# Attention scores straight from the node rows, weights loaded and folded a stage earlier, edge counts a stage later

## What was changed

The score of target node i and source node j in head h is a sum of a term of i, a term of j and a constant. The changed kernel folds `w_s` with each half of `a_w` into 512 x 8 matrices (`c.fold`), and the biases into one constant for each head (`c.offset`), on VectorE in `gcn` behind `find_places`. The 11 weight transfers move to the start of `gcn`. Their memory, `c.early`, is that of `w_mlp`, which is no longer read by then; in the attention loop `prob_t` and `head` lie in it.

In the preparation, TensorE starts with the transposes. Then it computes the rows (8 matmuls: fold as the stationary matrix, 512 columns of `x_t` moving), the columns (32 matmuls: a tile of `x_t` stationary, 8 columns of fold moving), and then `wx`. ScalarE copies the rows out, and SyncE stores and broadcasts them from there. VectorE adds the constant to the columns in PSUM. GpSimd's products, VectorE's reductions and the last transpose are gone. The ring of logarithm tiles is 3 deep (it was 2).

The counting of edges (64 matmuls) moves to the node stage: on TensorE between the transposes and the wait for `loaded`, into the PSUM bank that the second half of `p0` uses; ScalarE copies the numbers out, and TensorE waits for this copy (`numbers_out`) before it computes `p0`.

```diff
@@ -570,11 +570,35 @@
+def gat_inputs(c):
+
+    stack = c.early_stack
+    c.early = sbuf(c, "early_weights", [P, LAYERS * FB * D], F32, stack)
+    c.w_mlp = c.early[:].rearrange("p (l f o) -> p l f o", l=LAYERS, f=FB)
+    c.w_s = c.early[:, 0:FB * D].rearrange("p (f h d) -> p f h d", f=FB, d=DH)
...
+    c.offset = c.early[:, at + HEADS:at + 2 * HEADS]
+    c.fold = c.early[:, at + 2 * HEADS:at + (2 + 2 * FB) * HEADS].rearrange("p (n f h) -> p n f h", n=2, f=FB)
+    c.gat_in = stack.enter_context(c.nc.semaphore("gat_inputs_loaded"))
+    c.gat_inputs_in = 16 * (HEADS + 3)
+def load_gat_inputs(c, sp):
+
+    for h in range(HEADS):
+        sp.dma_start(c.w_s[:, :, h, :], c.ins["L1_gnn_Ws"][h].rearrange("(f p) d -> p f d", p=P)).then_inc(c.gat_in, 16)
+    sp.dma_start(c.w_b, c.ins["L1_gnn_Wb"].rearrange("h d -> (h d)").partition_broadcast(P)).then_inc(c.gat_in, 16)
+    sp.dma_start(c.a_w, c.ins["L1_gnn_a_w"].partition_broadcast(P)).then_inc(c.gat_in, 16)
+    sp.dma_start(c.a_b, c.ins["L1_gnn_a_b"].partition_broadcast(P)).then_inc(c.gat_in, 16)
...
-    c.w_mlp = sbuf(c, "w_mlp", [P, LAYERS, FB, D], F32, stack)
@@ -679,6 +703,21 @@
+        def fold_scores(dve, known):
+
+            dve.wait_ge(c.gat_in, c.gat_inputs_in)
+            each = h[:].rearrange("p f (h d) -> p f h d", d=DH)
+            for n in (1, 0):
+                known(nc.vector.tensor_tensor(
+                    each, c.w_s, c.a_w[:, :, n * DH:n * DH + DH].unsqueeze(1).to_broadcast([P, FB, HEADS, DH]),
+                    ALU.mult))
+                known(nc.vector.tensor_reduce(c.fold[:, n, :, :], each, AX, ALU.add))
+            both = each[:, 0, :, :]
+            known(nc.vector.tensor_tensor(both, c.a_w[:, :, 0:DH], c.a_w[:, :, DH:], ALU.add))
+            known(nc.vector.tensor_tensor(both, both, c.w_b.rearrange("p (h d) -> p h d", d=DH), ALU.mult))
+            known(nc.vector.tensor_reduce(c.offset, both, AX, ALU.add))
+            known(nc.vector.tensor_tensor(c.offset, c.offset, c.a_b, ALU.add))
+            @block.sync
+            def _(sp):
+                load_gat_inputs(c, sp)
+                sp.wait_ge(c.gat_in, c.gat_inputs_in)
                 find_places(dve, known)
+                fold_scores(dve, known)
...
-    s_rows = c.nc.dram_tensor("s_rows", [HEADS * NB, P], F32, kind="Internal").ap()
+    s_rows = c.nc.dram_tensor("s_rows", [HEADS, N], F32, kind="Internal").ap()
-            prod = sb("prod", [P, 2, 2, D])
-            atleast = sb("atleast", [P, 2, NB, P])
-            row_sb = sb("row_sb", [P, P])
+            atleast = sb("atleast", [P, AHEAD, NB, P])
+            s_row = sb("s_row", [HEADS, N])
...
             def _(sp):
...
-                sp.wait_ge(s_taken, 1)
-                sp.dma_start(s_rows, row_sb[0:HEADS * NB, :]).then_inc(s_stored, 16)
+                sp.wait_ge(rows_taken, 1)
+                sp.dma_start(s_rows, s_row[:]).then_inc(s_stored, 16)
                 sp.wait_ge(s_stored, 16)
                 for h in range(HEADS):
-                    row = s_rows[h * NB:(h + 1) * NB, :].rearrange("b n -> (b n)")
-                    sp.dma_start(s_all[:, h, :], row.partition_broadcast(P)).then_inc(s_arrived[h], 16)
-            all_loaded = 16 * (HEADS + 3)
+                    sp.dma_start(s_all[:, h, :], s_rows[h, :].partition_broadcast(P)).then_inc(s_arrived[h], 16)
-                def number(b0, b1):
-                    for b in range(b0, b1):
-                        for k in range(NB):
-                            last = nc.tensor.matmul(number_ps[:, b:b + 1], counts(c, k, b), c.ones[:, 0:1],
-                                                    start=(k == 0), stop=(k == NB - 1))
-                    last.then_inc(numbers_ready, 1)
-
-                number(0, NB // 2)
                 pe.wait_ge(turned_out, NB)
-                pe.wait_ge(loaded, all_loaded)
+                for half in range(2):
+                    for f in range(FB):
+                        last = nc.tensor.matmul(row_ps[:, half, :], c.fold[:, 1, f, :],
+                                                x_t[:, f, half * D:half * D + D], start=(f == 0), stop=(f == FB - 1))
+                last.then_inc(rows_ready, 1)
+                for b in range(NB):
+                    for f in range(FB):
+                        last = nc.tensor.matmul(col_ps[:, b, :], x_t[:, f, b * P:b * P + P], c.fold[:, 0, f, :],
+                                                start=(f == 0), stop=(f == FB - 1))
+                last.then_inc(cols_ready, 1)
...
-                number(NB // 2, NB)
-                pe.wait_ge(wx_out, NB)
-                pe.wait_ge(reduced, 2 * NB)
-                nc.tensor.transpose(ps[0][0:HEADS * NB, 0, :], s_i[:].rearrange("p h b -> p (h b)"), c.ident[:]) \
-                    .then_inc(s_turned, 1)
-
+                act.wait_ge(rows_ready, 1)
+                nc.scalar.copy(s_row[:], row_ps[:].rearrange("h n i -> h (n i)")).then_inc(rows_taken, 1)
...
-                act.wait_ge(numbers_ready, 2)
-                nc.scalar.copy(c.numbers[:], number_ps[:]).then_inc(numbers_out, 1)
-                act.wait_ge(s_turned, 1)
-                nc.scalar.copy(row_sb[0:HEADS * NB, :], ps[0][0:HEADS * NB, 0, :]).then_inc(s_taken, 1)
-                pool.wait_ge(loaded, all_loaded)
-                for b in range(NB):
...
-                        nc.gpsimd.tensor_tensor(prod[:, b % 2, n, :].rearrange("p (h d) -> p h d", d=DH),
-                                                wx[:, b, :, 0:DH], a_w[:, :, n * DH:n * DH + DH], ALU.mult) \
-                            .then_inc(prod_ready, 1)
-                def reduce(b):
-                    for n, term in ((1, s_i), (0, t_j)):
-                        dve.wait_ge(prod_ready, 2 * b + 2 - n)
-                        nc.vector.tensor_reduce(term[:, :, b], prod[:, b % 2, n, :].rearrange("p (h d) -> p h d", d=DH),
-                                                AX, ALU.add).then_inc(reduced, 1)
+                for b in range(AHEAD):
+                    mask(b)
+                dve.wait_ge(cols_ready, 1)
+                nc.vector.tensor_tensor(t_j[:], col_ps[:].rearrange("p b h -> p h b"),
+                                        c.offset.unsqueeze(2).to_broadcast([P, HEADS, NB]), ALU.add) \
+                    .then_inc(t_ready, 1)
+                dve.wait_ge(t_ready, 1)
+                nc.vector.tensor_scalar(t_low[:], t_j[:], 0.2, None, ALU.mult).then_inc(t_ready, 1)
                 dve.wait_ge(set_up, 1)
                 for b in range(NB):
+                    add_log(b)
+                    if b + AHEAD < NB:
+                        mask(b + AHEAD)
                     dve.wait_ge(wx_ready, b + 1)
                     nc.vector.tensor_tensor(wx[:, b, :, 0:DH], ps[b % 4][:].rearrange("p a (g d) -> p (a g) d", d=DH),
-                                            w_b[:].rearrange("p (h d) -> p h d", d=DH), ALU.add).then_inc(wx_out, 1)
...
-                        reduce(b - 1)
-                reduce(NB - 1)
-                dve.wait_ge(reduced, 2 * NB)
-                nc.vector.tensor_tensor(t_j[:], t_j[:], a_b[:].unsqueeze(2).to_broadcast([P, HEADS, NB]),
-                                        ALU.add).then_inc(t_ready, 1)
-            prob_t = sb("prob_t", [P, PS, NB, P])
+            prob_t = c.early[:, 0:PS * N].rearrange("p (s k i) -> p s k i", s=PS, k=NB)
-            head = sb("head", [P, 2, D])
+            head = c.early[:, PS * N:PS * N + 2 * D].rearrange("p (s d) -> p s d", s=2)
...
@@ -1234,8 +1237,14 @@
                 last.then_inc(turned, 1)
+            for b in range(NB):
+                for k in range(NB):
+                    last = nc.tensor.matmul(ps[5][:, b:b + 1], counts(c, k, b), c.ones[:, 0:1], start=(k == 0),
+                                            stop=(k == NB - 1))
+            last.then_inc(numbers_ready, 1)
             pe.wait_ge(turned_out, NB)
             pe.wait_ge(loaded, all_loaded)
+            pe.wait_ge(numbers_out, 1)
@@ -1293,6 +1302,8 @@
+            act.wait_ge(numbers_ready, 1)
+            nc.scalar.copy(c.numbers[:], ps[5][:, 0:NB]).then_inc(numbers_out, 1)
             act.wait_ge(loaded, all_loaded)
@@ -1869,16 +1880,18 @@
+        with ExitStack() as c.early_stack:
+            gat_inputs(c)
+            with ExitStack() as c.gcn_stack:
+                gcn_inputs(c)
+                order_edges(c)
...
+                gcn(c)
+                clear_semaphores(c)
+            gat(c)
```

More of the change, by code:

```diff
@@ L798, in gat @@
     ON_DVE = (2, 6)
-    (loaded, turned, turned_out, wx_ready, wx_out, prod_ready, reduced, set_up, atleast_made, mask_made, logs_ready,
-     lnready, s_turned, s_taken, s_stored, step, sloped, topped, probs_ready, probs_turned, probs_out, sums_ready,
-     heads_out) = (semaphore(c, "gat_" + n) for n in (
-         "loaded", "turned", "turned_out", "wx_ready", "wx_out", "products_ready", "reduced", "set_up",
```

(52 more changed lines are left out.)

35 lines of the change are left out of this document (11 added, 24 removed).

## What the kernel has to compute

```python
for h in range(Ws.shape[0]):                       # 8 heads, 64 features each
    Wx = x @ Ws[h] + Wb[h]
    s = Wx[v_tgt] @ a_w[h, :d] + Wx[v_src] @ a_w[h, d:] + a_b[h]
    s = leaky_relu(s, negative_slope=0.2)
    alpha = segment_softmax(s, v_tgt, n)
    outs.append(segment_sum(alpha[:, None] * Wx[v_src], v_tgt, num_segments=n))
```

## Baseline

| what | value |
|---|---|
| time, median of 3 runs | 1556.94 us (1551.32 to 1558.68) |
| the profiled execution's own time | 1552.31 us |
| its span, first to last instruction | 1550.4 us |
| mean granted TensorE clock over the span | 0.927 of full speed |
| PE busy | 1379.4 us (89%) |
| DVE busy | 1145.0 us (74%) |
| ACT busy | 779.7 us (50%) |
| POOL busy | 733.9 us (47%) |

### Profiler output for the unedited kernel

How to read it: one execution, slowest core, us unless ns; L and a number is a source line. 1 busy time by engine, 2 the same in 40 slices (tenths; PEclk the granted TensorE clock), 3 DMA queues, 4 the chain that set the end, 5 groups by cost and what they waited for, 6 DMA issues and landing times. The chain is left out here.

```text
span 1550.4 us, 22449 instructions
## 1 busy us (share of the span) xinstructions
PE 1379.4 (89%) x6771; PEld 820.1 (53%) x6771; DVE 1145.0 (74%) x2024; ACT 779.7 (50%) x1997; POOL 733.9 (47%) x768
## 2 busy tenths in 40 slices
PE   5589899899997939999957599999999999985998
PEld 3245577644444539989855344444444444443443
DVE  8977588641206578999936599999999999996023
ACT  2155355300000238979734188878787878761100
POOL 0000399537750357100004588888888888840000
PEclk9889999999998858979878799999999999997999
DMA  8994000000001020500011544444444444401001
GB/s 234 51 113 153 1 2 2 1 8 16 15 11 40 8 113 16 81 1 1 1 37 41 186 140 143 153 152 144 144 150 154 143 147 146 150 25 36 26 14 41
DMA packets 96964, 117.81 MB, mean 76 GB/s; under 512 B 50065, under 2 KB 78225, under 8 KB 96849
## 3 DMA queue, kind: packets, MB, share of 16 engines
q1 hardware_dynamic: 80497, 44.83, 16.5%
q0 software_dynamic: 16352, 71.55, 14.9%
HBM read 96.02 MB, written 11.55 MB: 69 GB/s over the span
## 5 line engine op out<-in xcount | busy, mean ns | idle before, releaser
L431 POOL TENSOR_SCALAR hot_i<-iota_row,il 128x128 f32<-128x128 bf16 x125 | 108.1, 881 | 178.8 <-DVE il L453 172.0
L1426 POOL DMA_INDIRECT far<-far_rows,far_node x150 | 167.6, 1118 | 43.9 <-issue 26.6
L613 POOL DMA_INDIRECT records<-recs,place_i x136 | 137.1, 1008 | 87.4 <-issue 40.9
L1041 PE MATMUL sum_ps<-wx,prob_t 128*128 128x65 f32 x1024 | 140.2, 297 | 12.2 <-DVE prob_t L1073 12.2
L1041 PEld LDWEIGHTS sum_ps<-wx,prob_t 128*128 128x128 f32 x1024 | 138.2, 217 | 13.9 <-DVE prob_t L1073 13.9
L1574 ACT ACTIVATE far<-far,recs 128x128 f32<-128x128 f32 x450 | 138.6, 386 | 0.0
L367 PE MATMUL perm_ps<-hot_high,hot_low 128*128 128x400 f32 x272 | 97.3, 521 | 21.4 <-ACT hot_high L237 21.4
L708 PE MATMUL gcn_ps<-pair,hs 128*128 128x512 f32 x256 | 112.0, 600 | 3.2 <-DVE hs L771 3.2
L1471 PE MATMUL near_ps<-near_parts,hot_t 128*128 x450 | 89.0, 335 | 10.4 <-DVE hot_t L1603 10.4
L1563 ACT ACTIVATE pair<-f_ps,recs 128x256 f32<-128x256 f32 x150 | 72.0, 480 | 51.7 <-PE s_ps L1507 51.7
L777 DVE SCALAR_TENSOR_TENSOR h<-gcn_out_ps,root_p,bias_gcn 128x512 f32<-128x512 f32 x16 | 12.0, 752 | 116.0 <-PE gcn_out_ps L718 116.0
(11 more groups left out here) (332 smaller groups left out, 3272.8 us busy)
## 6 DMA issues: line engine op xcount, KB each, us to landing
pair<-zeros SPq DMA_DIRECT2D x1, 8576.0 KB, 58.5
places<-local_rows SPq DMA_DIRECT2D x75, 64.0 KB, 3.9
s_all<-s_rows SPq DMA_DIRECT2D x8, 512.0 KB, 7.8
records<-empty_record SPq DMA_DIRECT2D x1, 2925.0 KB, 70.7
far<-far_rows,far_node POOLq DMA_INDIRECT x150, 4.7
recs<-in_edge_attr SPq DMA_DIRECT2D x1, 2176.0 KB, 26.8
records<-recs,place_i POOLq DMA_INDIRECT x136, 2.2
w_gcn<-in_L_gnn_W_gcn SPq DMA_DIRECT2D x2, 1024.0 KB, 7.4
```

The lines of the kernel that those rows point to most:

```text
L431: nc.gpsimd.tensor_scalar(hot_i[:, g % 2, k, 1, :], c.iota_row[:], il[:, t + k:t + k + 1], None, ALU.is_equal).then_inc(hot_i_ready, 1)
L613: c.nc.gpsimd.indirect_dma_start(c.rows[:, :], bass.IndirectOffsetOnAxis(ap=c.place_i[:, t:t + 1], axis=0), c.recs[:, t, :], None).then_in ...
L1041: last = nc.tensor.matmul(sum_ps[b % 2][:, h // 4, at:at + DH + 1], prob_t[:, n % PS, k, :], wx[:, k, h, :], start=(k == 0), stop=(k == NB ...
L1426: nc.gpsimd.indirect_dma_start(far[:, u % UNROLL, k, :], None, c.far[:, :], bass.IndirectOffsetOnAxis(ap=far_node[:, t:t + 1], axis=0)) \
```

## Expected

No single engine bounds the launch; in the preparation the limit passes from TensorE to VectorE to a transfer chain. Preparation −20.5 and node-stage counting +16.1 give −4.4 us; from 1554.6 that is 1550.2, stated as 1551, range 1541 to 1561.

## On the chip

Run time went down by 0.66%.

The changed kernel takes 1543.42 us (median of four runs, 1542.38 to 1546.69) against 1555.8 for the kernel before: ratio 0.9934, 95% interval 0.9911 to 0.9956. Timed again later, 1546.15 against 1554.61: 0.9947, 0.9933 to 0.9960. The forecast was 1551 us, a gain of 4.4; measured are 8 to 10 by the ratios. The profiled executions have spans of 1550.4 us before and 1540.5 after.

What follows compares the result with a forecast made beforehand.

Steps and rivals of the forecast that it cites:

- Preparation, −20.5: From the preparation's start to the attention loop: loop starts at 550.4 in place of 570.9, a gain of 20.5 us.
- the two hand-overs: Preparation's end: 0.4 us from last matmul to bias add, 0.6 us from there to the loop's start.
- The chain of transfers: Preparation's end before the change: turn, copy, store, eight broadcasts hold the loop's start; claimed to go to zero beside `wx`.
- Weights and fold in the graph convolution, 0: Graph convolution: early loads and a fold of about 12 us fit into VectorE's 46 us gap, costing 0.
- Rows at full clock, 6.9 us: Preparation, behind the transposes: 16 row records at 0.433 us each, 6.9 us; at 1.2 GHz, 6.9 us more.
- Counting in the node stage, +16.1: Node stage ahead of `p0`: counting delays the root by 17.1 us; less half the clock credit, +16.1 us.
- the earlier of the two ends: Node-stage counting: clock falls after 2.6 us, 104 records take 22.4 us, counting lasts to 830.4.
- The credit behind the root: Node-stage matmuls behind the root: shorter idle may keep the clock up, returning 2 us; half counted.
- The later end of the fall: Node-stage counting: clock falls after 4.5 us, counting lasts to 828.6; 829.5 was taken.
- Attention loop, 0: Attention loop: which blocks take 24.5 or 27.8 us is redrawn by the earlier start; nothing entered in the sum.
- The rival of the loop: Attention loop: two fewer long blocks, −6.6 us (1544), chance 0.14; two more, +6.6 us (1558), chance 0.06.

Runs made afterwards that it cites:

- late fold: Changed kernel with weight loads and fold put back in the preparation, where TensorE waits for the fold: 1567.16 us, ratio 1.0116 to the kernel before.
- the two later executions: The unmodified changed kernel profiled once more (1546.40 us), and again when timed a second time (1546.15 us, ratio 0.9947 to the kernel before).
- after: The changed kernel itself, set against the kernel before: 1543.42 us, ratio 0.9934.
- the timed one: The unmodified changed kernel, timed again beside the one-addition kernel on one chip: 1546.15 us, ratio 0.9947 to the kernel before.
- one and three additions: Changed kernel with one or three extra 128x1024 VectorE additions ending the preparation; with one, timed 1550.10 us, ratio 0.9976 to the kernel before.

## Afterwards

### Why the prediction was right, and where it was not

- **Preparation, −20.5: measured −20.2.** Each step stands where it was put: rows at 502.5, their end at 509.5 (509.4), columns to 518.9 (519.0), the clock falling inside them, the last addition over at 550.1 (549.8), the loop at 550.4. That the end agrees to 0.1 us is partly luck: `wx` lost 2.9 us to the low clock where 2 were forecast, and the two hand-overs behind it took 0.3 us in place of 1.0. The chain of transfers went to zero and `wx` is late next. The late fold shows which half of the change pays: 14.8 us hang on the early loads and fold.
- **Weights and fold in the graph convolution, 0: held.** 11.6 us for an estimate of 12, in a hole of 46.
- **Rows at full clock, 6.9 us: measured 7.03.** That is 0.44 us a record; in the late fold, where TensorE had been idle for 15.5 us, 0.56 on average (8.91/16). The Trainium skill ("TensorE: Matmul & The Clock Gate", Part 4: PE-mode transpose) would have had the rows start at 1.2 GHz behind the transposes; the trace disagrees here too.
- **Counting in the node stage, +16.1: measured +16.5, +17.8 and +17.8.** It took 25.03 us instead of 24.1, and the clock fell 2.5 us after its first record, near the earlier of the two ends. (That end was read a little late: the mean of 0.90 in the earlier trace rows puts the fall at 807.6, 2.2 us behind the transposes and not 2.6.) The credit behind the root, counted by half, came in full in all three: 1.13, 1.12 and 1.12 us in place of 2.08 for the first two records, and the first exponential 3.4 us behind the root in place of 5.2. What the two later executions lose is farther on, at the gate's last matmuls, which ran at 1.2 GHz there; the first profile of after, and the timed one:

```profile
834.61 7.13 PE L1279 MATMUL node_ps<-pair,w_g 128*128 128x512 f32 x16 [1.48 <-DVE pair L1364]
```

```profile
814.47 1.12 PE L1257 MATMUL node_ps<-x_t,w_g 128*128 128x512 f32 x2 [1.72 <-ACT length L1313]
836.73 9.08 PE L1279 MATMUL node_ps<-pair,w_g 128*128 128x512 f32 x16 [0.32 <-DVE pair L1364]
```

  The later end of the fall occurred too: in the late fold and in the first profiles with one and three additions the clock fell 5.1 us into the counting, which took 22.6 us, and the credit did not come.
- **Attention loop, 0: this is the term that was mis-sized.** It was kept out of the sum as something "drawn anew", and measured −3.3: in all three executions of the changed kernel the first block is 2.9 us shorter, and behind it the pattern of long and short blocks is that of the kernel before, although the loop starts 20 us sooner. But the −3.3 is not a fixed gain of the change. The kernel without the counting has the same code up to the node stage, and its loop took 227.6 us, as long as in the kernel before (227.5 and 227.4). So it is luck as far as the runs show, though the first block came out the same each time. The rival of the loop had the right place, but two blocks of 3.3 us as its price.

The terms measured in the three executions of after sum to −5.7 to −7.0 us, from −20.2, −3.3 and +16.5 to +17.8, against −4.4 in the forecast; without the loop they are −2.4 to −3.7, so the two terms that were forecast gave slightly less than stated. (In the forecast 828.6 should be 828.8 by its own figures, and 1550.2 was rounded up to 1551 without a reason; neither matters.) The ratios give 8 to 10. Between 1 and 5 us stay open: stages of unchanged code that vary by 1 to 3 us between executions (529.1 or 526.5 us for the edges) would have to fall in favour of the changed kernel more often, and that was not shown. Also open is what sets the moment at which the clock returns in the loop: it was not the idle time ahead alone (13.20 us in the kernel before and 12.88 with the counting moved only, and the clock back behind 15 and 3 us). An addition ahead of the loop gave a first block of 33.8 in place of 35.0 us in all three profiles that have one; how it does so was not shown.

### What to carry to other kernels

Work that is moved must be priced where it lands: taken out of the preparation alone, the counting gave back 8 of its 13.8 us there, since it had covered a transfer; it cost 17 where `p0` stood behind it, and 3 in four pieces in front of existing waits. Small matmuls in a long row cost twice here, by their own slow records and by the cold start of the dense work behind; dealt out among dense blocks they cost neither. Where a loop's blocks have two lengths, profile several executions, and kernels with the same code up to there, before calling a difference chance or gain: here the first block came out the same each time, the loop behind it did not, and one added instruction of 1.2 us cost 4.

### What the runs showed of the hardware that was not expected

Most of GpSimd's indirect transfers here take 0.97 us to issue, but 2.86 and 3.07 us while VectorE multiplies two operands of 128x2048; beside VectorE's sums of the same size they take 0.97 again. The first ended at 336.25, the product at 333.12 + 2.29 = 335.41: about one ordinary issue behind it. The Trainium skill ("SBUF — State Buffer", Who interferes with whom) says that a VectorE instruction with two inputs in SBUF contends with a GpSimd instruction that reads SBUF; this scatter, which reads its places there, agrees with it. In the late fold, where VectorE does not multiply at this point, the issues there take 0.96 to 0.98 us. The longer issues cost nothing here: GpSimd waits 37.8 us at the end of the stage.
